# Expert stage: the last rows of w1 and w3 in one block, and a wait for each block ahead of the second product

## The edit

The weights w1 and w3 are laid out in five full blocks each, and a sixth block that holds the last 42 rows of w1 in its columns 0 to 41 and the last 42 rows of w3 in columns 64 to 105 (zeros between). For that block PE runs one set of six matmuls with 106 columns of weights, where it ran two sets of six with 42. ACT writes the Silu of partitions 0 to 41 to partitions 64 to 105, and DVE multiplies there, writing the product to partitions 0 to 41. The split weights grow from 2728 to 2772 columns. In the second product PE waits ahead of each block for that block's low part; before, it waited ahead of the first block for five, and ahead of the last for the sixth.

```diff
-    HID = W13 // (2 * CB)
-    SIZE = [min(P, HID - q * P) for q in range(HB)]
+    MAIN = (HB - 1) * P
+    SECOND = 64
+    SHARED = W13 // CB - 2 * MAIN
+    SIZE = [P] * (HB - 1) + [SHARED - SECOND]
...
-                    for which in range(2):
+                    for which in range(2 if q < HB - 1 else 1):
+                        size = SIZE[q] if q < HB - 1 else SHARED
                         for c in range(CB):
-                            col = (which * CB + c) * HID + q * P
+                            col = (which * CB + c) * MAIN + q * P if q < HB - 1 else 2 * CB * MAIN + c * SHARED
                             for n, (a, b) in enumerate(PAIRS):
-                                mm = pe.matmul(up[0:SIZE[q], q % BANKS, which, :], w13s[k2][:, a, col:col + SIZE[q]],
+                                mm = pe.matmul(up[0:size, q % BANKS, which, :], w13s[k2][:, a, col:col + size],
...
                 for q in range(HB):
-                    if q in (0, HB - 1):
-                        pe.wait_ge(s_hlo, HB * t + (HB if q else HB - 1))
+                    pe.wait_ge(s_hlo, HB * t + q + 1)
...
-                    act.activation(act1[0:SIZE[q], q % 2, :], up[0:SIZE[q], q % BANKS, 0, :], ACT.Silu).then_inc(s_a1, 1)
+                    at = 0 if q < HB - 1 else SECOND
+                    act.activation(act1[at:at + SIZE[q], q % 2, :], up[0:SIZE[q], q % BANKS, 0, :],
+                                   ACT.Silu).then_inc(s_a1, 1)
...
-                    dve.tensor_tensor(hidf[0:SIZE[q], q % 2, :], act1[0:SIZE[q], q % 2, :],
-                                      up[0:SIZE[q], q % BANKS, 1, :], ALU.mult).then_inc(s_hid, 1)
+                    at, which = (0, 1) if q < HB - 1 else (SECOND, 0)
+                    dve.tensor_tensor(hidf[0:SIZE[q], q % 2, :], act1[at:at + SIZE[q], q % 2, :],
+                                      up[at:at + SIZE[q], q % BANKS, which, :], ALU.mult).then_inc(s_hid, 1)
```

More of the change, by code:

```diff
@@ L2489, in moe_layout @@
     hb = -(-hid // P)
+    main = (hb - 1) * P
     w13 = np.stack([w.transpose(0, 2, 1).reshape(NE, C // P, P, hid) for w in (w1, w3)], 1)
+    full = np.ascontiguousarray(w13[..., :main].transpose(0, 3, 1, 2, 4)).reshape(NE * P, -1)
+    rest = np.zeros((NE, P, C // P, 64 + hid - main), w1.dtype)
+    rest[..., :hid - main] = w13[:, 0, :, :, main:].transpose(0, 2, 1, 3)
+    rest[..., 64:] = w13[:, 1, :, :, main:].transpose(0, 2, 1, 3)
     down = np.zeros((NE, hb * P, C), w2.dtype)
     down[:, :hid] = w2.transpose(0, 2, 1)
-    return (np.ascontiguousarray(w13.transpose(0, 3, 1, 2, 4)).reshape(NE * P, -1),
+    return (np.concatenate([full, rest.reshape(NE * P, -1)], 1),
             np.ascontiguousarray(down.reshape(NE, hb, P, C).transpose(0, 2, 1, 3)).reshape(NE * P, -1))
```

## The program it belongs to

```python
h1 = jnp.einsum('nc,ehc->neh', flat, w1)      # C = 256, H = 682
h3 = jnp.einsum('nc,ehc->neh', flat, w3)
h = jax.nn.silu(h1) * h3
y = jnp.einsum('neh,ech->nec', h, w2)
out = jnp.einsum('ne,nec->nc', gates, y)
```

## Baseline

| what | value |
|---|---|
| median of 3 runs | 4933.15 us (4931.28 to 4942.5) |
| profiled execution, its own time | 4947.38 us |
| span of its trace | 4945.6 us |
| first and last matmul of the first product (L2166) start | 4263.4 and 4843.4 us |
| busy in 4600 to 4700 us: PE, DVE, ACT, POOL | 94.32, 61.86, 60.56, 38.42 us |
| granted TensorE clock in 4600 to 4700 us | 1.00 |
| DMA in 4600 to 4700 us | 187 GB/s, engines busy 0.51 |

### Its profile

One profiled execution on the slowest core, in us unless ns is written; L12 is line 12 of the kernel. 1 busy time (PEld: TensorE's weight loads), 2 busy tenths in 40 slices (PEclk: granted clock), 3 DMA queues, 4 the chain that ended last, 5 costly groups with the idle time before them and its releaser, 6 DMA issues. The chain is left out here.

```text
span 4945.6 us, 76098 instructions
## 1 busy us (share of the span) xinstructions
PE 4136.9 (84%) x28688; PEld 3630.6 (73%) x28688; DVE 3631.8 (73%) x3292; ACT 2813.1 (57%) x4362; POOL 3039.2 (61%) x1453
## 2 busy tenths in 40 slices
PE   8878988988888888988988988677999973499994
PEld 4368777787777787777777777566888852499993
DVE  5679999999999999999999999732333343365663
ACT  5566567567667657657657756444444431365652
POOL 0069999999999999999999999500000002433335
PEclk9989999999999999999999999887999985799996
DMA  2466766666766757766756766623000041454543
GB/s 111 175 205 224 231 230 223 220 223 231 236 214 234 232 201 226 254 204 220 240 202 229 244 205 214 206 100 137 9 5 8 9 108 37 160 193 180 189 181 109
DMA packets 298968, 872.81 MB, mean 176 GB/s; under 512 B 29866, under 2 KB 116786, under 8 KB 289698
## 3 DMA queue, kind: packets, MB, share of 16 engines
q1 hardware_dynamic: 280994, 764.53, 46.3%
q0 software_dynamic: 17664, 104.12, 5.9%
HBM read 778.35 MB, written 90.18 MB: 176 GB/s over the span
## 5 line engine op out<-in xcount | busy, mean ns | idle before, releaser
L918 POOL TENSOR_TENSOR sc_hc<-sc_hst,sc_crow 128x1024 f32<-128x1024 f32 x640 | 1507.6, 2364 | 210.9 <-DVE sc_hst L966 180.3
L966 DVE TENSOR_TENSOR_SCAN sc_hst<-sc_da,sc_ring 128x1024 f32<-128x1024 f32 x640 | 1442.6, 2275 | 159.6 <-ACT sc_ring L838 103.5
L698 PE MATMUL sc_ring<-sc_table,sc_ut 128*128 128x128 f32 x10240 | 1293.8, 281 | 76.8 <-DVE sc_hst L966 40.1
L698 PEld LDWEIGHTS sc_ring<-sc_table,sc_ut 128*128 128x128 f32 x10240 | 1233.4, 197 | 99.7 <-issue 51.8
L728 PE MATMUL sc_yps<-keep_identity,sc_hc 128*128 128x128 f32 x8192 | 1038.5, 276 | 315.2 <-POOL sc_hc L918 315.2
L728 PEld LDWEIGHTS sc_yps<-keep_identity,sc_hc 128*128 128x128 f32 x8192 | 918.0, 142 | 396.7 <-POOL sc_hc L918 363.2
L911 POOL TENSOR_TENSOR sc_dbx<-sc_dtx,sc_brow 128x1024 f32<-128x1024 f32 x384 | 910.4, 2371 | 261.1 <-DVE sc_dtx L947 261.1
L838 ACT ACTIVATE sc_da<-sc_dt,sc_nega 128x1024 f32<-128x1024 f32 x640 | 728.2, 1142 | 308.6 <-DVE sc_hst L966 303.3
L966 DVE TENSOR_TENSOR_SCAN sc_ring<-sc_ring,sc_dbx 128x1024 f32<-128x1024 f32 x384 | 872.7, 2273 | 4.3 <-ACT sc_ring L838 3.6
L838 ACT ACTIVATE sc_ring<-sc_dt,sc_nega 128x1024 f32<-128x1024 f32 x384 | 427.9, 1114 | 613.7 <-DVE sc_hst L966 333.3
L974 DVE TENSOR_TENSOR sc_hc<-sc_ring,sc_crow 128x1024 f32<-128x1024 f32 x384 | 470.4, 1225 | 17.3 <-DVE sc_ring L966 4.3
(11 more groups left out here) (216 smaller groups left out, 5028.4 us busy)
## 6 DMA issues: line engine op xcount, KB each, us to landing
sc_crow<-scratch_rows SPq DMA_DIRECT2D x1024, 512.0 KB, 4.8
sc_brow<-scratch_rows SPq DMA_DIRECT2D x96, 512.0 KB, 6.1
sc_src<-scratch_xc SPq DMA_DIRECT2D x64, 512.0 KB, 5.7
scratch_sorted<-so_zero SPq DMA_DIRECT2D x40, 256.0 KB, 5.8
mo_xr<-scratch_sorted SPq DMA_DIRECT2D x40, 256.0 KB, 8.5
scratch_y<-mo_yo SPq DMA_DIRECT2D x40, 256.0 KB, 8.3
scratch_sz<-fr_sz SPq DMA_DIRECT2D x4, 2048.0 KB, 6.6
scratch_xc<-fr_xco SPq DMA_DIRECT2D x4, 2048.0 KB, 7.5
```

The source lines that it names most:

```text
L698: mm = pe.matmul(out[:, t * P:(t + 1) * P], ut[:, g % 2, t, :], table[:, r, t, :], start=True, stop=True)
L918: pool.tensor_tensor(hc[:, U % HCS, :], hst[:, grank(U) % HS, :], crow[:, U % CRING, :], ALU.mult).then_inc(s_hg, 1)
L966: dve.tensor_tensor_scan(ordered(out), ordered(decay), ordered(inputs), 0.0, ALU.mult, ALU.add).then_inc(s_h, 1)
```

## Measured

Faster: a run takes 1.5% less time than it did.

The kernel after takes 4857.27 us (median of 4 runs, 4847.76 to 4862.98), the kernel before 4934.53 us beside it: a ratio of 0.9845, 95% interval 0.9829 to 0.9862, or 77 us less (68 to 84 by the interval). The time lies just under the predicted range of 4860 to 4890.

A forecast was written before the change was run, and what follows sets the result against it. PE was taken to bound the expert stage: 0.72 us for matmuls plus 0.85 us for the wait, less 0.1 us for added waits, gives 1.47 us times 40 tiles, about 59 us, so 4874 us, 8 in 10 between 4860 and 4890.

The forecast's parts named there:

- The six matmuls saved: First product, expert stage: 66 matmuls instead of 72 at 0.12 us each save 0.72 us a tile.
- as many operations as before: Last hidden block: DVE and ACT handle it with an unchanged number of operations; no time was given.
- the old wait: PE's wait ahead of the second product: 34.1 us over 40 tiles, 0.85 us a tile, would be saved.
- four added waits: Second product: four more waits on PE cost an estimated 0.1 us a tile, taken off the saving.
- the strongest way to the other side: Second product: each added wait breaks PE's pipelining; four at 0.45 us cost 1.8 us a tile, near 4942 us; slower 0.03.
- its own bound of 0.3 us each: Second product: 36 matmuls take 4.63 us, not 4.3, so a break in pipelining may cost up to 0.3 us.
- what might close in: Expert stage: next rows ready 2.67 us before PE takes them; weights land within 10.8 us, under a 13.2 us tile.

## Afterwards

### Why the direction was right and the size too small

The change took two things from each of the 40 tiles: six matmuls of 72 in the first product, by a shared last block of weights, and the wait for the fifth hidden block ahead of the second product. The kernel took 4857.27 us against 4934.53, 77 us less, where 59 us and 4874 us were forecast.

The main cause of the gain: PE, which sets the pace of the expert stage, started each tile's second product only when the fifth of six hidden blocks was ready. With a wait for each block it starts 0.35 us after the transposes instead of 1.44, and the fifth block is done about 1.1 us before PE reaches it. The new waits alone, on the old weight layout, shortened the stage by 42.6 us (from 580.0 to 537.4) and took the kernel to 4889.49 us, against 4932.4 for the kernel before in those runs.

The six matmuls saved are worth what was forecast, but only with the new waits. The prediction had 0.72 us a tile for them, and 0.74 was measured. With the shared block alone, under the old waits, the kernel took 4931.4 us, 1.0005 of before (0.9987 to 1.0023): PE finished the first product 0.73 us earlier and waited 0.77 us longer. The fifth block's low part comes behind the sixth block's work on ACT and DVE and ended 10.00 us after the tile's first matmul, where it had ended at 9.97. The prediction said that ACT and DVE handle the last block with as many operations as before. That is so, but both were still busy with the next tile's weights, and the operation behind each of the two that move the shared block between partitions starts 0.12 and 0.11 us later than it did. In the whole change this costs PE nothing, because it no longer waits there. So the two parts do not simply add: alone they shorten the stage by 0.3 and 42.6 us, together by 72.6. The prediction listed them as two separate pieces of PE's stream and did not say that the first is worth nothing without the second; adding them was right only because both were made.

The mechanism was right; the step that failed is a term of the sum, the old wait. The forecast was 0.72 us for the matmuls and 0.85 us for the wait, less 0.1 us for four added waits, 1.47 us a tile. The wait was worth 1.08 us, and the added waits cost nothing that shows. The 0.85 came from the time listed as idle, which begins at the listed end of the last transpose. But that end is no limit to the next matmul: after the change the second product starts 0.35 us after the first transpose, while the transposes are listed until 0.60. The 0.25 us between counted as busy time of PE, and the wait covered them too. The Trainium skill, in "Perfetto Trace Analysis", section "Tensor Engine Instruction (MATMUL, LD_WEIGHTS)", says that the profiler works out a matmul's end instead of observing it. This case's traces fit that, with 0.35 against 0.60 us; they do not tell whether the listed end is late or the next matmul starts before the last one ends.

The added waits cost nothing to be seen: from the second product's start to the next tile's, 4.55 us with two waits, 4.53 with six in the kernel after. By the starts of the single matmuls in the traces, PE goes from one block to the next in 0.114 to 0.116 us ahead of the second to the fifth block, with a wait there or without. That answers the strongest way to the other side that the prediction named, waits that break PE's stream at 0.45 us each. (By its own bound of 0.3 us each, four would have cost 1.2 us, less than the 1.57 us saved.) That bound came from the second product's 4.63 us, where 36 matmuls at 0.12 would take 4.3. The excess is not at the waits: it lies in four starts 0.20 to 0.22 us apart, behind the first matmul and around the sixth block, whose matmuls work on 42 rows instead of 128. The two at that block's start are there, with 0.21 and 0.22 us, also in a kernel with no wait ahead of it. Why a change of rows costs this is not shown.

Together the tile became 1.84 us shorter, where 1.47 was forecast: of the 0.37 us between, 0.23 are the wait, 0.10 the added waits and the rest the two products. 0.37 us times 40 is 15 us, and with the 59 us forecast 74. The stage bears this out: from 580.0 to 507.4 us, 72.6 less between the first and the last matmul of the first product, and about 1.5 us of the wait in the last tile behind it. That would have given about 4860 us, the edge of the range. The other 3 us, of the 77 by the medians, are not explained by the stage. The interval of the ratio, 68 to 84 us, holds both 74 and 77, and the stage's start wandered from 4237.8 to 4263.4 us over five traces of kernels whose code ahead of it is the same.

The parts of the prediction on what might close in were right: no other engine holds PE up after the change. The next tile's rows are ready 0.60 us before PE takes them (mean of the tiles; 2.60 us before the change), so a further saving of more than about 0.6 us a tile, as an estimate, would make PE wait for them. The weight gathers land within 11.6 us, less than a tile of 12.81 us. A kernel with two waits instead of six, the first for four blocks and the second, ahead of the fifth, for the last two, gave 4874.76 us and a stage of 521.9 us: 58.1 of the 72.6 us, with no more waits than before. Nearly all that is missing, 0.39 us a tile, is the wait for the fourth block.

### What to carry to other kernels

On an engine that works in program order, a wait should ask only for what the next instruction reads; when a wait asks for more, shortening the work ahead of it may bring nothing, as 0.73 us a tile brought nothing here. Size a wait on PE by start-to-start distances, and compare them with a place where the same instructions follow each other without a wait; here the listed idle time, 0.85 us, was less than the 1.08 us to be gained. Before adding two savings, ask what the first would be worth if the second were not made.

### What the runs showed of the hardware

Four 128-column transposes are listed as 0.60 us of PE, but a matmul that does not wait starts 0.35 us after the first of them. In the kernel with two waits, a gap 0.37 us longer than that shows no listed wait on PE in 32 of 40 tiles.

A matmul with 106 columns of weights over 256 rows takes as long as one with 42: from start to start 0.118 us in the kernel after and 0.116 in the kernel before, by the single matmuls of the traces. Where the second product goes from blocks of 128 rows to one of 42, the next start comes after 0.21 and 0.22 us instead of 0.12, in all five kernels.

A wait on a semaphore that has already been met did not lengthen PE's stream by an amount that the traces show: 0.114 to 0.116 us from block to block, with and without.

In the three kernels with the shared block, the Silu that reads partitions 0 to 41 and writes 64 to 105, and the product that does the reverse, overlap no neighbour. The next operation starts 0.01 to 0.04 us behind their listed end, on ACT and on DVE; in the two kernels with the old layout it starts 0.07 to 0.11 us ahead of it.

The time ahead of the expert stage differed by up to 25.6 us between traces of kernels with the same code there.
